# Moving one half of an elementwise multiply from VectorE to GpSimd in a transformer block on eight cores

### Which function is being tuned?

```python
def act_quant(x):
    scale = 127.0 / jnp.clip(jnp.max(jnp.abs(x), axis=-1, keepdims=True), 1e-05)
    return jnp.clip(jnp.round(x * scale), -128, 127) / scale

def bit_linear(x, w):                      # forward value
    return jnp.einsum('bsd,hd->bsh', act_quant(x), weight_quant(w))

x = x + attention(layernorm(x))            # x: (8, 2048, 1024) f32
h = bit_linear(layernorm(x), w1)           # 1024 -> 4096
h = depthwise_conv1d(h.transpose(0, 2, 1), conv_w, conv_b)   # 3 taps along the sequence
h = silu(h.transpose(0, 2, 1))
x = x + bit_linear(h, w2)                  # 4096 -> 1024
```

### Which lines change?

VectorE no longer multiplies slices 0 and 1 of `hsil` by `s2row`. GpSimd multiplies all four slices, in the order 0 to 3, before the rest of its work in the group. In the last group the same holds. The consumers are as before.

```diff
                 for e in range(8):
                     bpar = (g * 8 + e) % 2
-                    if qg >= 0 and e < 2:
-                        emit_hmul_ve(qg, e)
...
                     GE.wait(toks[("s2row", g)])
...
-                    for sl in (2, 3):
+                    for sl in range(4):
                         for c in range(8):
                             hh = 8 * sl + c
                             hsl = hsil[:, GRP * hh:GRP * (hh + 1)]
...
             emit_Q_pool(NGRP - 1)
-            emit_hmul_ve(NGRP - 1, 0)
-            emit_hmul_ve(NGRP - 1, 1)
             for sl in range(4):
                 emit_shift(NGRP - 1, sl)
```

### What does the profiler show before the change?

The page is one execution under the profiler, slowest core; times in us unless marked ns, Lnnn a source line. Parts: engine busy times, 40 slices in busy tenths (PEclk is TensorE's granted clock), DMA queues, the critical chain, the costliest instruction groups (busy, mean ns, idle before and its releaser), DMA issues.

```text
span 2144.1 us, 23766 instructions; the slowest of 8 cores (2128.3 to 2144.1 us)
## 1 busy us (share of the span) xinstructions
PE 1098.4 (51%) x7038; PEld 599.1 (28%) x7038; DVE 1058.4 (49%) x2042; ACT 829.2 (39%) x904; POOL 280.6 (13%) x255
## 2 busy tenths in 40 slices
PE   0478884344544445551142437466273564767655
PEld 0133331122222212221031323233132332443422
DVE  1444443432255546563545646547455474656560
ACT  3100000878764456650243251542424515262612
POOL 0000000000000000000011312213113231242320
PEclk9989885555665556555576668678686786889777
DMA  7310010663433364346432321223203222242300
GB/s 216 120 40 20 1 60 19 221 231 142 173 101 136 119 196 148 118 148 197 146 96 81 108 69 59 96 82 108 88 28 121 89 79 89 70 132 74 118 20 20
DMA packets 108273, 224.03 MB, mean 104 GB/s; under 512 B 4593, under 2 KB 70258, under 8 KB 104050
## 3 DMA queue, kind: packets, MB, share of 16 engines
q1 hardware_dynamic: 94962, 172.18, 25.0%
q0 software_dynamic: 13184, 50.34, 6.6%
HBM read 188.94 MB, written 33.55 MB: 104 GB/s over the span
## 4 chain that ended last, share of the span: by engine, by line
DVE 34%; PE 20%; DMA 18%; ACT 14%; issue 10%; DVEq 1%; SPq 1%; ACTq 0%; POOL 0%; POOLq 0%
PE psQK L75 7%; DMA wbuf<-w1t 6%; PE psO L75 6%; DVE t1s L75 5%; DVE amx L75 5%; DVE hsil L75 4%; DVE smalls L75 4%; DMA wbuf<-w2t 4%; DMA x1t<-x1scr 3%; ACT hf L75 3%; DVE tmpc L75 3%; DVE cbuf L75 3%; ACT PT L75 3%; ACT hq L75 2%; PE psM L75 2%
## 5 line engine op out<-in xcount | busy, mean ns | idle before, releaser
L75 PE MATMUL psM<-xqT,t1b 128*128 128x258 bf16 x2048 | 334.6, 334 | 360.3 <-DVE cbuf L75 352.3
L75 ACT ACTIVATE PT<-psS,smalls 128x1024 bf16<-128x1024 f32 (+1 forms) x320 | 315.6, 986 | 199.0 <-PE psS L75 171.3
L75 PEld LDWEIGHTS psM<-xqT,t1b 128*128 128x128 bf16 x2048 | 236.4, 119 | 457.6 <-issue 390.0
L75 ACT ACTIVATE tmpc<-psM,convb_s,convw_s 128x256 f32<-128x256 f32 x256 | 144.5, 565 | 386.2 <-PE psM L75 255.8
L75 PE MATMUL psS<-qT,kT 64*128 64x512 bf16 x640 | 171.1, 540 | 213.4 <-ACT PT L75 213.2
L75 PE MATMUL psO<-t2T,hq 128*128 128x512 bf16 x1024 | 223.8, 381 | 35.5 <-ACT hq L75 35.4
L75 DVE SCALAR_TENSOR_TENSOR tmpc<-psM,convw_s,tmpc 128x256 f32<-128x256 f32 x256 | 123.7, 483 | 233.7 <-ACT tmpc L75 212.2
L75 POOL TENSOR_TENSOR hsil<-cbuf,hsil 128x1024 f32<-128x1024 f32 x64 | 150.5, 2352 | 540.3 <-ACT hsil L75 540.2
L75 PE MATMUL psPV<-vaug,PT 128*128 128x65 bf16 x2176 | 114.3, 234 | 91.2 <-DVE PT L75 91.2
L75 ACT ACT_TABLE_LOAD x26 | 33.4, 1283 | 322.4 <-DVE nrm L75 154.8
L75 PEld LDWEIGHTS psO<-t2T,hq 128*128 128x128 bf16 x1024 | 100.1, 98 | 157.9 <-issue 39.9
(11 more groups left out here) (80 smaller groups left out, 1104.9 us busy)
## 6 DMA issues: line engine op xcount, KB each, us to landing
t1b<-t1scr SPq DMA_DIRECT2D x64, 1024.0 KB, 5.4
wbuf<-w1t SPq DMA_DIRECT2D x32, 1024.0 KB, 6.4
wbuf<-w2t SPq DMA_DIRECT2D x32, 1024.0 KB, 6.0
xstage<-x POOLq DMA_DIRECT2D x16, 512.0 KB, 3.9
x1st<-x POOLq DMA_DIRECT2D x4, 2048.0 KB, 9.8
x1scr<-x1st POOLq DMA_DIRECT2D x4, 2048.0 KB, 9.3
t1scr<-t1s SPq DMA_DIRECT2D x16, 512.0 KB, 3.6
t2scr<-t1s SPq DMA_DIRECT2D x16, 512.0 KB, 3.2
```

The lines of the kernel that those rows point to most:

```text
L75: inst = getattr(self.raw, name)(*a, **kw)
```

### How fast was the old version?

| quantity | value |
|---|---|
| median time of two runs | 2153.18 us (2147.1 to 2159.26) |
| time of the profiled execution | 2145.63 us |
| its span on the slowest core (core 2) | 2144.1 us |
| spans of the eight cores | 2128.3 to 2144.1 us |
| PE busy | 1098.4 us (51%) |
| DVE busy | 1058.4 us (49%) |
| ACT busy | 829.2 us (39%) |
| POOL busy | 280.6 us (13%) |
| mean granted TensorE clock, core 2 | 0.714 of full speed |
| hmul on DVE | 128 instructions, 92.2 us, mean 721 ns |
| hmul on POOL | 128 instructions, 93.6 us, mean 732 ns |
| DVE, share of the chain that ended last | 34% |
| DMA, share of that chain | 18% |
| POOL, share of that chain | 0% |

### What did the forecast say?

The prediction took a chain of waits across DVE, ACT and in-order POOL as the bound; 19 us (five groups with the x1t load), 10 us (two without) and 7 us (end) sum to 36 us, giving 2189 us, range 2174 to 2206.

### Did it help?

Change in run time: +1.6%.

| quantity | before | after |
|---|---|---|
| median time | 2147.26 us (10 runs) | 2182.99 us (11 runs) |
| ratio to before | | 1.0165, 95% interval 1.0138 to 1.0193 |
| span of the slowest core, profiled execution | 2144.1 us | 2181.2 us |
| DVE busy | 1058.4 us | 966.5 us |
| POOL busy | 280.6 us | 372.1 us |

What follows compares the result with a forecast made beforehand.

Steps and rivals of the forecast that it cites:

- What VectorE gains is lost in waiting: Per group, the some 13 us taken from VectorE are lost waiting for cbuf and x1t, behind GpSimd's 27.7 us of multiplies.
- The five groups with an activation load (x1t): VectorE waits last for x1t, issued 5.6 us later but meeting less traffic: 3.8 us of delay per group, 19 us.
- The two groups without that load: Convolution of block 2 waits for the silu of block 0 until 31.0 us, not 26.1: about 5 us each, 10 us.
- The tail: At the kernel's end GpSimd finishes slice 3 at 2105.9; two ACT passes end at 2110.1 instead of 2103.1: 7 us.
- The way to over 2% slower: x1t load, right behind the 1 MB x1g load, lands no faster or slower: 45 us, 2199 us; over 2% slower, chance 0.35.

### Why was the prediction right?

The time was forecast at 2189 us, within 2174 to 2206, most likely within 2% of before; it is 2182.99 us, 1.65% slower. The forecast started from a time of 2153.18 us for the kernel before; ten runs put that at 2147.26 us. The forecast difference was +36 us and the measured one is +35.7 us. The cause was foreseen; that the two differences agree this closely is in part luck, as the terms of the sum show below.

**The main cause.** GpSimd works in program order, and its thirty-two multiplies (27.7 us) stand ahead of the silus of blocks 0 and 1. In group 5 the sigmoid of block 0 had ended 12.2 us after the first multiply, but its silu started only at 28.4 us. VectorE's convolution of block 2, which reuses the buffer that this silu reads, was held up by it for 13.27 us and started at 30.9 us instead of 26.1. In the seven groups such waits add up to 91.6 us, more than the 80.6 us of multiplies that VectorE was relieved of there. With the same multiplies on GpSimd but slices 2 and 3 placed behind those silus, the kernel took 2115.29 us, 29.5 us less than before the change instead of 35.7 us more. By the Trainium skill, page "Perfetto Trace Analysis", section "Tensor Engine Instruction (MATMUL, LD_WEIGHTS)", VectorE, ScalarE and GpSimd run strictly first in, first out; the trace agrees, with a silu that was ready 16.2 us before it ran.

**What VectorE gains is lost in waiting: right.** The stretches named here and below are measured in the profiles between VectorE's copies of the scale row, one per group, on the slowest core. The multiplies on VectorE were no free work. With slices 0 and 1 left unscaled on both engines, the kernel took 2097.73 us, and the seven groups 42.3 us less. The change itself made these groups 32.4 us longer, so in front of GpSimd's silus the same multiplies cost 42.3 + 32.4 = 74.7 us. With VectorE's multiplies kept and 11.95 us of unused multiplies added to GpSimd's queue, the seven groups took 19.9 us more, although VectorE was relieved of nothing.

**The five groups with an activation load (x1t), 3.8 us each, 19 us: right in size, but the load is not the main limit.** The forecast let VectorE wait last for this load, issued 5.6 us later and landing sooner, as it would meet less traffic. These groups took 19.7 us more, 2.9 to 5.1 us each. In group 5 the load was issued 33.2 us after the first multiply instead of 27.7, and VectorE went on 4.05 us after the issue instead of 7.03, while the DMA engines moved 135 GB/s instead of 267. So the load did land sooner, and by more than was forecast: counted from GpSimd's first multiply, VectorE took up the loaded tile 16.8 us later in the five groups together, not 19. The other 2.9 us arose elsewhere in the groups and were not traced, so the close agreement of this term is partly luck. And the wait for the load was short, 1.72 us in group 5, as VectorE had only just ended block 2, itself late by the wait for the silu. With the load issued ahead of the multiplies VectorE no longer waited for it, and yet these groups took 15.0 us more than before.

**The two groups without that load, 5 us each: somewhat low.** They took 12.7 us more, 6.4 and 6.2 us. The forecast took the start of block 2 from group 5, 26.1 us after the first multiply, where VectorE's second slice ends later. In group 6 it had been 25.2 us (1895.21 less 1870.03), and after the change 31.5 us (1917.89 less 1886.36).

**The tail, 7 us: right to 1 us.** It took 8.1 us more. GpSimd needs 27.6 us for four slices, and the last rounding ended 31.8 us after the first multiply instead of 24.9, the 7 us of the forecast. The forecast had no term for the matrix multiplications behind it: they took 30.30 us instead of 29.26. TensorE had been idle for 36.12 us instead of 28.86, and its granted clock then stood at the lower level (0.50 of full speed) for 5.1 us instead of 3.0 before it rose.

**The way to over 2% slower did not come.** It needed the load to land no faster than before behind the 1 MB load in its queue. In the five groups VectorE went on 5.8 to 7.0 us after the issue before, and 3.8 to 4.7 us after it now.

**The sum.** 19.7, 12.7 and 8.1 are 40.5 us, where 36 were forecast; the part ahead of the first scale row, which the change does not touch, was 3.3 us shorter in this profile than in that of before, which leaves 37.1 us of span. This last piece is chance: over the slowest cores of seven profiles it moved between 1179.6 and 1195.8 us. By the medians over the eight cores the three stretches lost 38.8 us. So the terms were forecast some 3 to 4.5 us too low in sum, and the agreement of 36 with 35.7 us is closer than that of its parts.

What stays open is which split would be cheapest. With only slice 1 given back to VectorE the kernel took 2137.6 us, ratio 0.9958 with an interval of 0.9915 to 1.0001, so it isn't slower than before. A split of the last group alone wasn't tried.

### What carries over to other kernels?

An engine that is busy for 13% of the span can still be the wrong place for more work: what counts is which of its later instructions somebody waits for, and when their inputs are ready. Before moving work onto an idle engine, write down its order of instructions, add the new time ahead of the first one that others wait for, and compare its new end with the moment at which the waiting engine went on before. Here 6.9 us more fitted: the silu then ended some 2 us before the 26.1 us at which VectorE had gone on. With 13.8 us more it ended some 4.6 us after that. If it doesn't fit, look at the order of the queue before the amount of work: the same thirty-two multiplies made the kernel 1.65% slower in one order and 1.6% faster in another.

### What did the runs show of the hardware?

Where both engines multiplied `hsil` by the scale row, VectorE was held up and GpSimd hardly was. In group 5 GpSimd took 13.86 us for sixteen multiplies beside VectorE and 27.66 us for thirty-two alone, 0.87 and 0.86 us each. VectorE took about 0.77 us for one beside it, but for the first of each of its two slices (0.44 us), and 0.44 us once GpSimd had ended. Chain of the kernel before in group 5, start us, us, what:

```profile
1758.19 0.44 DVE hsil L75
1758.72 0.77 DVE hsil L75
1759.58 0.44 DVE hsil L75
...
1761.70 0.44 DVE hsil L75
1762.23 2.40 DVE hsil L75
```

GpSimd's multiplies ended at 1759.19. The last line is one VectorE multiply that took 2.40 us; GpSimd's silu ran from 1762.00 for 2.34 us in that trace, and the multiply ended 0.29 us after it. By the Trainium skill, page "SBUF — State Buffer", section "Who interferes with whom", a VectorE instruction with two inputs in SBUF contends with a GpSimd instruction that reads SBUF. The trace agrees: 2.40 us instead of 0.44, for a multiply that began 0.23 us after the silu. The sixteen multiplies thus took VectorE 12.93 us in that group; undisturbed, at 0.53 us from start to start, they would have taken about 8.5 us, an estimate from these rows.

A multiply took 0.73 us on GpSimd and 0.44 us on VectorE undisturbed, 1.7 times as long. The Trainium skill, page "GPSIMD Engine Reference", section "Engine selection", gives about twice for elementwise work with two inputs; the trace shows somewhat less.

Sixteen unused multiplies of the same size, both of whose inputs were the scale row and whose output was another buffer, took GpSimd 11.95 us against 13.85 us for those in place on `hsil`. Which of the two differences makes them faster wasn't tried.
